# Cutting a step of an attention and expert kernel into four scoring and weighing parts instead of three

## The chip, the cores and the metric

One core of one Trainium2 chip runs the whole program. The time is the device time of one execution in microseconds; before the change three runs took 3867.73, 3869.16 and 3869.77 us, median 3869.16.

## What is computed

Inputs are 8 images of 64 x 64 positions with 64 channels and 8 texts of 128 rows with 64 channels. The reference, cut to what matters:

```python
h = tokens(x)                       # batch norm, 3x3 depthwise convolution, linear layer: (8, 4096, 64)
h = concatenate([h, txt], axis=1)   # (8, 4224, 64)
h = h + attention(layernorm(h))     # one head of 64, softmax(Q K^T / 8 + bias) V,
                                    # bias = sum of beta[n] * cos(2 pi |i - j| / T[n])
h = h + ffn(layernorm(h))           # 16 experts, the best 2 of each row, softmax of their two logits:
                                    # y = x + sum of weight * (relu(x w1 + b1) w2 + b2)
                                    # layernorm(y) * gamma + beta
```

## The kernel before

**Tiling.** A batch has 4224 rows, that is 33 key tiles of 128 (TILES) or 11 chunks of 384 query rows (CHUNKS). After a first stage that makes the tokens, the kernel goes through 88 steps (8 batches of 11 chunks). Step n does the attention of query chunk n over all 33 key tiles of its batch. In its gaps it does other chunks' work: it prepares the queries of chunk n+1 and their softmax shift, the keys and values of chunk n+11, the gate of chunk n-2, the expert blocks of an earlier batch, and the mixing of expert rows of a still earlier one. A last stage drains the experts of the last batch.

**A step on TensorE** (function step at L1331). It first makes the queries of the next chunk (L1190). Then for each key tile t it issues score (L1234, L1235): two matmuls into one of three score buffers. ScalarE turns the scores into probabilities (exponential, L1001) in a ring of 12 slots. At the end of each part of the step TensorE weighs that part's tiles (weigh, L1244): a unit is two tiles, whose matmuls go to the two halves of the accumulator's rows, and each tile counts two matmul instructions in the trace. The parts are the stretches between the entries of CUTS (L615): 12, 12 and 9 tiles. The order is written out by hand; each engine's instructions run in the order in which they are written, and semaphores tie the engines together.

**The tops.** For the shift of the next chunk's softmax TensorE also computes the next chunk's scores in 25 pieces (top, L1211), at the tiles listed in TOPS_AT, and VectorE reduces each to a maximum (reduce, L1498). There are two buffers, so top k waits until reduce k-2 is through. Tops and reduces are numbered from 0 here: top 10 belongs to tile 15, top 13 to tile 19, top 16 to tile 23 and top 19 to tile 26.

**What else is placed by CUTS.** LAST_TOP (L618) holds the number of the last top of each part, and VectorE's step (L1679) hangs on it: behind the first of these come shift_of_y, moments_z_of and shift_of_x; behind the second choose (the two best experts, L1545 to L1558), shift_of_z (L1461) and mix (the weighted sum of the fetched expert rows and its moments, L1632 to L1640); two reduces later keys_low (L1482). SPLIT_AT and LOGITS_AT (L619) place the gate's turn (L1260) and its logits (L1266) on TensorE. The turn of the new keys (L1185) comes behind the second part's weighing. On ScalarE, copy_split and normalise_y come behind the last tile of the first part, normalise_x (L1012) and normalise_again (L1054, it writes y, on which mix builds) behind the last of the second; keys_high (L985, L986) and exp_gap (L1036) follow at KEYS_AT and RATIO_AT (L620).

**What is not placed by CUTS.** The three stages of each expert block (turn L1288, first product L1296, second product L1305) are spread evenly over the tiles by spots (L671), with ScalarE's copy (L1040) and relu (L1046) and VectorE's add_bias (L1618) between them; blocks_at (L644) says which step has how many, and the first step of a batch builds its table on VectorE (L1588 to L1609). GpSimd issues, in each step, the gather of expert rows for mix (L907), the roots of the variances (L879, L883, L914), finish_rows (L921 to L925; its first multiplication frees y), the copy of values (L867) and the scatter (L895).

Of the kernel before, what the change touches and what calls it, by code (L numbers as in the profile page):

```python
# [30 lines left out]
TILES = SEQ // P  # L31
# [425 lines left out]
def fuse(nc, d, weights, residual, mean, rstd, eye, scratch, out):  # L457
# [10 lines left out]
    with ExitStack() as ctx:  # L468
# [143 lines left out]
        block = ctx.enter_context(nc.Block())  # L612


        CUTS = (0, 12, 24, TILES)  # L615
        TOPS_AT = (2, 3, 4, 6, 7, 8, 10, 11, 12, 13, 15, 16, 17, 19, 20, 22, 23, 24, 25, 26, 27, 29, 30, 31, 32)
        assert len(TOPS_AT) == MAXES
        LAST_TOP = [sum(1 for t in TOPS_AT if t < cut) - 1 for cut in CUTS[1:]]  # L618
        SPLIT_AT, LOGITS_AT, RANK_AT = CUTS[1] - 1, CUTS[1] + 2, TILES - 1  # L619
        KEYS_AT, RATIO_AT = CUTS[2] + 1, CUTS[2] + 2  # L620
        X_OPS, Z_OPS, CHOOSE_OPS, PLACE_OPS, TABLE_OPS, MIX_OPS = 7, 7, 16, 5, 13, 13
# [357 lines left out]
        def _(act):  # L979
# [62 lines left out]
            def relu(k, n):  # L1042
                at = 2 * HIDDEN + 2 * CH
                act.wait_ge(S["hid_done"], k + 1)
                act.wait_ge(S["o_ready"], n)
                nc.scalar.activation(hidden, ps_block[:, 0:BLOCK], ACT.Relu,  # L1046
                                     bias=w_in[:, k % LOADS, at:at + 1]).then_inc(S["relu_done"], 1)
# [10 lines left out]
            def normalise_y(n):  # L1058
                act.wait_ge(S["y_shift"], n + 1)
                for t in range(NT):  # L1060
                    ins = nc.scalar.activation(y[:, t, :], y[:, t, :], ACT.Identity,
                                               bias=shift_y[:, t:t + 1], scale=rstd_y[:, t:t + 1])
                ins.then_inc(S["y_normed"], 1)
# [16 lines left out]
            def step(n):  # L1080
# [4 lines left out]
                for t in range(TILES):  # L1085
# [3 lines left out]
                    for what, k in spot.get(t, ()):  # L1089
                        if what == 0:  # L1090
                            copy_block(k)
                        elif what == 1:
                            relu(k, n)
                    if t == CUTS[1] - 1:
                        if rc is not None:
                            copy_split(rc)
                        if cp is not None:
                            normalise_y(cp)
                    if t == CUTS[2] - 1:
                        if prep:  # L1100
# [72 lines left out]
        def _(pe):  # L1173
# [14 lines left out]
            def queries(r):  # L1188
                p, c = parity(r)
                nc.tensor.matmul(misc[0:CH + 1, 0:CHUNK], w_query[:],  # L1190
                                 keys2[:, p * SEQ + c * CHUNK:p * SEQ + (c + 1) * CHUNK].bitcast(F32),
                                 start=True, stop=True).then_inc(S["g_ready"], 1)
# [138 lines left out]
            def step(n):  # L1331
                prep, nxt, spot = n + CHUNKS < STEPS, n + 1 < STEPS, spots(n)
                rc = r_chunk(n)
                if nxt:
# [4 lines left out]
                    queries(n + 1)  # L1339
                for a, z in zip(CUTS, CUTS[1:]):  # L1340
                    for t in range(a, z):
# [408 lines left out]
def early_fusion(nc, d, out):  # L1750
    with ExitStack() as ctx:
        def sb(name, shape, dt=F32):
            return ctx.enter_context(nc.sbuf_tensor(name, shape, dt))

        residual = sb("residual", [P, ALL_TILES, CH])
        mean = sb("mean", [P, ALL_TILES])
        rstd = sb("rstd", [P, ALL_TILES])
        eye = sb("eye", [P, P])
        weights = AttentionWeights(nc, ctx)
        scratch = Scratch(nc, ctx)  # L1760
        tokenise(nc, d, weights, residual, mean, rstd, eye, scratch)
        fuse(nc, d, weights, residual, mean, rstd, eye, scratch, out)
# [17 lines left out]
```

## Time and profile before

| | before |
|---|---|
| median of 3 runs | 3869.16 us (3867.73 to 3869.77) |
| profiled execution | 3870.23 us, span of its instructions 3868.2 us |
| TensorE matmul busy | 3443.1 us, 89% |
| VectorE busy | 2714.0 us, 70% |
| ScalarE busy | 2195.4 us, 57% |
| GpSimd busy | 1503.3 us, 39% |
| mean granted TensorE clock | 0.931 |

The steps begin at 320 us and end at about 3560 us. Matmuls are pipelined: one starts before the one ahead of it has ended, so the distance between two starts tells what an instruction costs, and a wait shows as a distance that is longer than usual. In the timeline a line can hold several instructions of one kind ("x24"): its first figure is the start of the first, its second the time from there to the end of the last.

### The profile page before, as it was taken

How to read it: one execution, taken by the hardware profiler on the slowest of the kernel's cores; microseconds unless marked ns; L12 is line 12 of the kernel's file. 1: busy time of each engine (PE TensorE's matmuls, PEld its weight loads, DVE VectorE, ACT ScalarE, POOL GpSimd, SP SyncE). 2: the span in 40 equal slices, each digit the busy share in tenths (PEclk: the TensorE clock that was granted, in tenths of full speed). 3: DMA queues.
4: the chain of work that ended last, by engine and by line, in shares of the span. 5: the costliest groups of instructions: out<-in, count | busy, mean ns of one | idle time of the engine just before them, and what ended most of it. 6: DMA issues, size and time to landing. Idle time of an engine off the chain costs nothing.

```text
span 3868.2 us, 67692 instructions
## 1 busy us (share of the span) xinstructions
PE 3443.1 (89%) x19831; PEld 2513.8 (65%) x19831; DVE 2714.0 (70%) x8359; ACT 2195.4 (57%) x5364; POOL 1503.3 (39%) x1788
## 2 busy tenths in 40 slices
PE   2329999999999999999999999999999999999550
PEld 1225666677777777777777777677777777777450
DVE  6866677676667777777777777777777777676344
ACT  1124555556556666666666666666666665666342
POOL 0010222222123544445454444445444453434557
PEclk6658999999999999999999999999999999999555
DMA  6633454333332222222222222222222222333351
GB/s 219 226 117 101 158 162 145 106 100 111 95 112 59 71 72 70 60 66 74 71 57 71 72 73 64 67 67 74 68 63 72 67 74 57 83 81 81 106 148 35
DMA packets 275367, 355.27 MB, mean 92 GB/s; under 512 B 91900, under 2 KB 256268, under 8 KB 273164
## 3 DMA queue, kind: packets, MB, share of 16 engines
q1 hardware_dynamic: 232952, 251.75, 23.4%
q0 software_dynamic: 33792, 51.97, 5.0%
q10 hardware_dynamic: 8256, 47.22, 3.2%
q8 instruction: 161, 2.64, 0.3%
q14 instruction: 206, 1.69, 0.2%
HBM read 278.60 MB, written 185.43 MB: 120 GB/s over the span
## 4 chain that ended last, share of the span: by engine, by line
PE 82%; DVE 4%; issue 2%; POOL 2%; ACT 1%; DMA 1%; SPq 0%; ACTq 0%; DVEq 0%; POOLq 0%
PE turned L1244 26%; PE tops L1211 15%; PE scores L1234 12%; PE scores L1235 12%; PE ps_block L1305 4%; PE ps_block L1296 2%; PE ps_block L1288 2%; PE tops L1253 2%; DVE maxima L1498 2%; PE tops L1218 2%; PE turned L1190 1%; PE turned L1185 1%; POOL probs L961 1%; POOL fetched L961 1%; PE turned L1260 1%
## 5 line engine op out<-in xcount | busy, mean ns | idle before, releaser
L1001 ACT ACTIVATE probs<-scores 128x384 f32<-128x384 f32 x2904 | 1363.4, 490 | 895.5 <-PE scores L1235 823.0
L1498 DVE TENSOR_REDUCE maxima<-tops 128x1 f32<-128x512 f32 x2112 | 1379.7, 686 | 536.1 <-PE tops L1211 515.3
L1234 PE MATMUL scores<-query,keys 100*128 100x384 f32 x2904 | 1025.1, 353 | 1.3
L1244 PE MATMUL turned<-probs,values 128*64 128x384 f32 x5808 | 1023.2, 491 | 0.0
L1211 PE MATMUL tops<-keys,next_q 100*128 100x512 f32 (+1 forms) x2376 | 970.5, 422 | 18.9 <-DVE maxima L1498 17.3
L1235 PE MATMUL scores<-query,keys 128*128 128x384 f32 x2904 | 986.2, 340 | 0.0
L895 POOL DMA_INDIRECT expert_rows<-split,places x528 | 517.3, 980 | 872.9 <-DVE split L1537 687.9
L1244 PEld LDWEIGHTS turned<-probs,values 128*64 128x64 f32 x5808 | 405.5, 137 | 471.7 <-issue 420.3
L1235 PEld LDWEIGHTS scores<-query,keys 128*128 128x128 f32 x2904 | 548.7, 189 | 101.2 <-issue 0.3
L1234 PEld LDWEIGHTS scores<-query,keys 100*128 100x128 f32 x2904 | 552.7, 190 | 26.9 <-issue 17.1
L1211 PEld LDWEIGHTS tops<-keys,next_q 100*128 100x128 f32 x2376 | 440.0, 191 | 151.6 <-DVE maxima L1498 77.4
L907 POOL DMA_INDIRECT fetched<-expert_out,places x384 | 372.8, 971 | 108.8 <-issue 108.8
L867 POOL COPY values<-normed 128x189 f32<-128x189 f32 x77 | 26.2, 341 | 587.2 <-ACT normed L1012 587.2
L914 POOL TENSOR_TENSOR rstd_y<-var_y,half 128x3 f32<-128x3 f32 x88 | 76.1, 865 | 333.8 <-DVE var_y L1640 333.6
L1305 PEld LDWEIGHTS ps_block<-w_in,summed 128*128 128x128 f32 x1344 | 190.2, 191 | 10.7 <-ACT summed L1046 1.0
L1305 PE MATMUL ps_block<-w_in,summed 128*128 128x64 f32 x1344 | 190.6, 264 | 0.0
L1511 DVE TENSOR_TENSOR query<-next_q,tops 1x384 fp32r<-1x384 f32 x88 | 48.0, 546 | 191.3 <-PE tops L1218 191.3
L341 DVE SCALAR_TENSOR_TENSOR conv<-padded,taps,conv 128x1024 f32<-128x1024 f32 x128 | 161.0, 1333 | 0.0
L1046 ACT ACTIVATE summed<-ps_block,w_in 128x256 f32<-128x256 f32 x336 | 158.6, 472 | 0.0
L990 ACT ACTIVATE next_q<-turned,b_query 65x384 fp32r<-65x384 f32 x88 | 50.8, 577 | 169.9 <-PE turned L1190 169.9
L1296 PE MATMUL ps_block<-block_t,w_in 128*128 128x256 f32 x672 | 137.6, 286 | 3.1
L1005 ACT ACTIVATE summed<-turned 128x384 f32<-128x384 f32 x88 | 43.1, 490 | 168.6 <-PE turned L1244 168.6
(175 smaller groups left out, 3888.0 us busy)
## 6 DMA issues: line engine op xcount, KB each, us to landing
w_in<-expert_weights SPq DMA_DIRECT2D x336, 192.5 KB
rows_in<-expert_rows SPq DMA_DIRECT2D x336, 128.0 KB
expert_out<-rows_out SPq DMA_DIRECT2D x384, 64.0 KB
keys<-expert_weights ACTq DMA_DIRECT2D x48, 192.5 KB, 3.2
expert_rows<-split,places POOLq DMA_INDIRECT x528
out<-result SPq DMA_DIRECT2D x88, 96.0 KB, 2.2
fetched<-expert_out,places POOLq DMA_INDIRECT x456
probs<-expert_rows SPq DMA_DIRECT2D x48, 128.0 KB, 2.7
```

Source lines behind the costliest of these rows:

```text
L341: ins = nc.vector.scalar_tensor_tensor(out=acc, in0=window, scalar=taps[:, k:k + 1], in1=acc, op0=ALU.mult, op1=ALU.add)
L895: nc.gpsimd.indirect_dma_start(scratch.x[b % 2], bass.IndirectOffsetOnAxis(places[:, n % RING, k, t:t + 1], 0), split[:, n % 2, t, :].bitc ...
L907: nc.gpsimd.indirect_dma_start(fetched[:, k, t, :], None, scratch.y[b % 2], bass.IndirectOffsetOnAxis(places[:, n % RING, k, t:t + 1], 0)) ...
L1001: nc.scalar.activation(probs[:, i, :], scores[t % SCORES][:, 0:CHUNK], ACT.Exp).then_inc(S["p_done"], 1)
L1046: nc.scalar.activation(hidden, ps_block[:, 0:BLOCK], ACT.Relu, bias=w_in[:, k % LOADS, at:at + 1]).then_inc(S["relu_done"], 1)
L1211: mm = nc.tensor.matmul(tops[k % 2][:, to:to + w], next_q[0:E1, r % 2, t * P:(t + 1) * P], keys1[0:E1, p * SEQ + a:p * SEQ + a + w], start ...
L1234: nc.tensor.matmul(to, keys1[0:E1, cols], query1[0:E1, at], start=True, stop=False)
L1235: nc.tensor.matmul(to, keys2[:, cols], query2[:, at], start=False, stop=True).then_inc(S["s_done"], 1)
L1244: mm = nc.tensor.matmul(acc[i * CH:(i + 1) * CH, 0:CHUNK], values[:, p, t, :], probs[:, t % P_SLOTS, :], start=(u == 0), stop=(t >= TILES ...
L1296: mm = nc.tensor.matmul(ps_block[:, 0:BLOCK], w_in[:, slot, part * HIDDEN:(part + 1) * HIDDEN].bitcast(F32R), block_t[:], start=part == 0, ...
L1305: mm = nc.tensor.matmul(ps_block[:, h * CH:(h + 1) * CH], hidden[:, h * P:(h + 1) * P], w_in[:, k % LOADS, at:at + CH], start=True, stop=True)
L1498: ins = nc.vector.tensor_reduce(maxima[:, t, j:j + 1], tops[k % 2][:, :], AX.X, ALU.max)
```

## The change

CUTS gets four entries' worth of parts: 8, 8, 8 and 9 tiles. All names that are made from CUTS[1], CUTS[2] and the first two entries of LAST_TOP take the new values with it. TOPS_AT, RANK_AT, spots and the ring of 12 slots stay.

```diff
@@ -612,7 +612,7 @@
         block = ctx.enter_context(nc.Block())
 
 
-        CUTS = (0, 12, 24, TILES)
+        CUTS = (0, 8, 16, 24, TILES)
         TOPS_AT = (2, 3, 4, 6, 7, 8, 10, 11, 12, 13, 15, 16, 17, 19, 20, 22, 23, 24, 25, 26, 27, 29, 30, 31, 32)
         assert len(TOPS_AT) == MAXES
         LAST_TOP = [sum(1 for t in TOPS_AT if t < cut) - 1 for cut in CUTS[1:]]
```

| | before | after |
|---|---|---|
| CUTS[1], CUTS[2] | 12, 24 | 8, 16 |
| LAST_TOP | 7, 16, 24 | 4, 10, 16, 24 |
| SPLIT_AT, LOGITS_AT | 11, 14 | 7, 10 |
| KEYS_AT, RATIO_AT | 25, 26 | 17, 18 |

## Rows read from the trace of the kernel before

**Rows 1.** The chain of work that ended last, shares of the span by engine

```profile
PE 82%; DVE 4%; issue 2%; POOL 2%; ACT 1%; DMA 1%; SPq 0%; ACTq 0%; DVEq 0%; POOLq 0%
```

**Rows 2.** Stretches: length; busy PE, PEld, DVE, ACT, POOL; clock; DMA share, GB/s

```profile
809.00:3176.00 2367.00, 2352.98 (x13934) 1732.58 (x13934) 1752.57 (x5683) 1516.90 (x3767) 1008.24 (x1220) 1.00 0.27 74
...
3604.00:3868.00 264.00, 90.29 (x388) 77.36 (x388) 102.08 (x492) 87.02 (x241) 168.41 (x177) 0.50 0.40 102
```

**Rows 3.** Timeline of TensorE, around weighing: start, us, engine, line, operation, tiles, count

```profile
2020.19 4.09 PE L1244 MATMUL turned<-probs,values 128*64 128x384 f32 x24
2024.21 0.50 PE L1211 MATMUL tops<-keys,next_q 100*128 100x512 f32 x1
...
2024.72 0.34 PE L1235 MATMUL scores<-query,keys 128*128 128x384 f32 x1
2024.90 0.40 PE L1211 MATMUL tops<-keys,next_q 100*128 100x512 f32 x1
...
2031.89 0.33 PE L1235 MATMUL scores<-query,keys 128*128 128x384 f32 x1
2032.16 4.09 PE L1244 MATMUL turned<-probs,values 128*64 128x384 f32 x24
...
2044.39 3.44 PE L1244 MATMUL turned<-probs,values 128*64 128x384 f32 x18
```

**Rows 4.** Timeline of TensorE in a four-block step, tiles 23 to 28

```profile
2181.66 0.39 PE L1211 MATMUL tops<-keys,next_q 100*128 100x512 f32 x1
...
2188.10 0.34 PE L1235 MATMUL scores<-query,keys 128*128 128x384 f32 x1
2188.36 0.50 PE L1211 MATMUL tops<-keys,next_q 100*128 100x512 f32 x1
...
2189.06 0.38 PE L1288 MATMUL ps_block<-eye,rows_in 128*128 128x128 f32 x2
2189.19 0.47 PE L1211 MATMUL tops<-keys,next_q 100*128 100x512 f32 x1
...
2190.10 0.34 PE L1235 MATMUL scores<-query,keys 128*128 128x384 f32 x1
2190.57 0.47 PE L1296 MATMUL ps_block<-block_t,w_in 128*128 128x256 f32 x2
```

**Rows 5.** Timeline of VectorE in the same four-block step: choose, mix, reduce 17 and 18

```profile
2183.04 0.20 DVE L1545 TENSOR_TENSOR biased<-turned,gate_bias 128x48 f32<-128x48 f32 x1
...
2185.26 1.38 DVE L1632 SCALAR_TENSOR_TENSOR y<-fetched,weight,y 128x64 f32<-128x64 f32 x6
...
2187.62 1.28 DVE L1498 TENSOR_REDUCE maxima<-tops 128x1 f32<-128x512 f32 x2
```

**Rows 6.** Timeline of TensorE in a five-block step: its start, top 16, top 19

```profile
2199.20 0.81 PE L1190 MATMUL turned<-keys,w_query 128*65 128x384 f32 x2
...
2219.56 0.39 PE L1211 MATMUL tops<-keys,next_q 100*128 100x512 f32 x1
...
2226.01 0.55 PE L1305 MATMUL ps_block<-w_in,summed 128*128 128x64 f32 x4
2226.38 0.50 PE L1211 MATMUL tops<-keys,next_q 100*128 100x512 f32 x1
```

**Rows 7.** Timeline of VectorE in the five-block step (in brackets: idle, releaser)

```profile
2223.28 1.39 DVE L1632 SCALAR_TENSOR_TENSOR y<-fetched,weight,y 128x64 f32<-128x64 f32 x6 [0.20 <-ACT y L1054]
...
2225.64 1.28 DVE L1498 TENSOR_REDUCE maxima<-tops 128x1 f32<-128x512 f32 x2
```

**Rows 8.** Timeline of ScalarE in the five-block step, the second normalisation

```profile
2222.07 1.10 ACT L1054 ACTIVATE y<-residual,mean,rstd 128x64 f32<-128x64 f32 x3
```

**Rows 9.** Timeline of TensorE in a batch's first step, top 5 at tile 8

```profile
2017.56 0.50 PE L1211 MATMUL tops<-keys,next_q 100*128 100x512 f32 x1 [1.19 <-DVE maxima L1498]
```

**Rows 10.** Timeline of GpSimd in the five-block step: last gather, first multiplication

```profile
2212.31 0.95 POOL L907 DMA_INDIRECT fetched<-expert_out,places  x1 [0.30 <-issue]
2214.16 0.59 POOL L921 TENSOR_TENSOR result<-y,gamma 128x192 f32<-128x192 f32 x1
```

## The prediction

> **What bounds the kernel now.** I read the chain that ended last first: 82% of the span is TensorE's own work, 4% VectorE's [rows 1]. Then the stretches, for where TensorE is not full. In the steps (809 to 3176 us) it is busy 2352.98 of 2367 us at a granted clock of 1.00, its 2.4 GHz level; the stage behind the steps runs at 0.50 (1.2 GHz) and two thirds empty [rows 2]. The change touches only the 88 steps. There TensorE has some 14 us in 2367 to win (0.6%, about 19 over all steps), and whatever it must do or wait for in addition counts in full. So I went on to the timeline of single steps, engine by engine, for two things: what a change from scoring to weighing costs TensorE, and what is late when TensorE does wait.
>
> A tile is two score matmuls 0.18 us apart, about 0.35 us; tops (some 0.25 each) and the three stages of each expert block lie in between. By the formulas of blocks_at a batch has one first step (with the expert table), then six steps of five blocks and four of four. Of the 88 steps 13 have no blocks yet, 7 are first steps, 10 have blocks but no mix, 48 have mix and prep (29 with five blocks, 19 with four), and 10 at the end have mix but no prep.
>
> **The change, part by part.** (a) One more break per step. The weighing itself stays: 6+6+5 units become 4+4+4+5, 17 both times, as 9 tiles take five units in either kernel. What is added is one more change of stream, which the rows price in three places [rows 3]. Into it: from a last score matmul to the first weighing matmul 0.27 us (2031.89 to 2032.16), from a score to a top 0.18 (2024.72 to 2024.90): 0.09 more. Inside: 24 weighing matmuls last 4.09 us and 18 last 3.44; two tiles run side by side, so these are 12 slots and 10, (4.09 - 3.44) / 2 = 0.325 each. From their start to the next work the 24 take 4.02 us (2020.19 to 2024.21), and 12 x 0.325 = 3.90 leaves 0.12. Behind it: the top that follows weighing lasts 0.50, one that follows a score 0.40: 0.10 more. Together 0.31 us on an engine with no slack: 88 x 0.31 = 27.3 us. With a block stage ahead of either it may be less; I keep 0.25 and 0.35 as ends.
>
> By a rule of the Trainium skill ("TensorE: Matmul & The Clock Gate", section "Step-by-step: what each phase is for") the next tile's weights are loaded while this tile's matmul runs, so a change of stream should cost nothing. By that rule the sum would be 27 us lower; here the rows do not agree with it.
>
> (b) What hangs on CUTS moves. Positions are written as CUTS[1] and CUTS[2], which now are 8 and 16, not 12 and 24. So the gate's turn goes from tile 11 to 7 and its logits from 14 to 10; VectorE's moments and shifts from behind reduce 7 to behind reduce 4; choose, shift_of_z and mix from behind reduce 16 (tile 23) to behind reduce 10 (tile 15); the turn of the new keys from ahead of tile 24 to ahead of tile 16, with ScalarE's normalisations before it and the key copies after. No operation is added. The place that matters is VectorE's run of choose and mix: reductions queue behind it on VectorE, TensorE's tops wait for the reductions (two buffers), and it is covered by the weighing of the same part. That cover shrinks from six units to four: 4 slots, 1.30 us.
>
> In a four-block step top 16 starts at 2181.66 and top 19 at 2188.36, 6.70 us later; TensorE was ready at 2188.10 + 0.18 = 2188.28, so it waits 0.08 [rows 4]. What it waits for is VectorE: choose from 2183.04, mix from 2185.26 without a gap, reduce 17 only at 2187.62, some 0.7 us long [rows 5]. So this cover is exactly used up. In the changed kernel the same chain runs from top 10 to top 13, at tiles 15 to 19. VectorE still needs 6.70. TensorE needs 6.62 - 1.30, plus 0.35 as tile 18 has no top and is scored in between, plus about 0.2 for the block turn that now falls at tile 17 (0.13 to the next work in rows 4, and the slower matmul behind it): 5.9. It waits 0.8, and the top after a wait is 0.10 slower (0.50, not 0.40): 0.9, less the 0.18 that it pays today, 0.72. Times 19 steps, 13.7 us.
>
> In a five-block step the stretch is 6.82 us and TensorE's own work fills it, as four matmuls of a block end just then [rows 6]. VectorE is a hair ahead (reduce 17 from 2225.64) and would be 0.2 further, had mix not waited for ScalarE [rows 7], whose second normalisation [rows 8] stood behind a block's relu at tile 23; at tile 15 no relu stands. VectorE then needs 6.55, TensorE 6.82 - 1.30 + 0.35 + 0.08 (top 10 follows a block turn) = 5.95: 0.6 + 0.1 = 0.7 us, times 29 is 20.3 us. The last ten steps, same chain without the keys' turn, I price alike: 10 x 0.7 = 7. Without mix the chain is 2.4 us shorter (2185.26 to 2187.62) and no wait arises.
>
> (c) What goes away. In the four-block step TensorE stands from 2190.10 to 2190.57 instead of 0.18 at tile 28 [rows 4], as ScalarE is behind after the key copies; with the matmuls around it I put that at 0.45. In the changed kernel this block stage falls at tile 20, behind the new wait, and ScalarE has caught up. Taken back in 23 steps: 10.4 us (ends 0 and 14).
>
> (d) First steps. TensorE idles 1.19 us for VectorE at tile 8 [rows 9]; there the new weighing lies, so that wait goes. But the two later pieces of the table then fall into the eight tiles ahead of choose and make its run later still. Between -1.3 and +2 us a step; the sign is open, and I take +0.6: 7 x 0.6 = 4 us.
>
> (e) GpSimd. The moved steps ask earlier for what it delivers. In the step that begins at 2199.20 [rows 6] its last gather is issued by 2213.26, 14.1 us in, and the multiplication that frees y for ScalarE's second normalisation ends at 2214.75, 15.5 us in [rows 10]. In the new order top 10 comes at about 13.7: top 16 is at 20.4 now, less eight tiles (2.8), six tops (1.5), two units (1.3) and some four block stages (1.1). The second normalisation, 2.5 us behind top 16 today and 2.2 without the relu, would start at 15.9 and mix at 17.1. I take the cost at nothing, with 0.4 us to spare; where that is gone, each 0.5 us is 58 x 0.5 = 29 us. When the gather lands no row shows: not before 14.1, and by 24.1, where mix began after a wait for ScalarE alone. I take it near the first, as GpSimd runs on at once.
>
> Sum: 27.3 + 13.7 + 20.3 + 7 - 10.4 + 4 = 61.9 us. The profiled execution took 3870.23 us (span 3868.2), 1.1 above the median of 3869.16, so 3932 there is 3931 as a median; I round to 3930.
>
> **The rivals.** *Mix waits for GpSimd.* The gather or the freeing of y is later than taken, by 0.5 to 1 us in each of 58 steps: 3960 to 3990. For it, the small margin; against it, GpSimd's early work starts from the step's beginning in both kernels. *The break is free.* Weights are loaded ahead, the slots overlap, only the waits count: 3930 - 27 = 3903. Against it, rows 3. It is what the skill's rule gives. *The wait does not come.* VectorE's run is hidden after all, as TensorE has more between tiles 16 and 19 than I count: 27 - 10 + 0 to 4, so 3887, and down to 3872 if most of today's idle goes too. *Breathers, on the other side.* Each weighing lets VectorE and ScalarE catch up, and four do it better than three: today's idle (19 us) and the slow restarts behind it (some 10) vanish, and the break lies in what was a wait. Place: tiles 8 and 24. Price -29 plus what is left of the break, 3841 to 3858. It decides from the point where choose and mix are through before TensorE's 5.9 us, which rows 5 miss by 0.8. *It doesn't do what it says* is not open: the part loop and the positions all read CUTS.
>
> **How the numbers follow.** Forecast 0.70 (3900 to 3960), GpSimd 0.08, free break 0.08, no wait 0.09 (some of it near 3872), breathers 0.05. Unknowns inside the forecast: break (-5, +4), waits 0.2 either way in 58 steps (12), lag taken back (-4, +10), first steps (-13, +10). The range goes down to 3885 for the case without the wait and up to 3965. Some 0.2% is about what a measurement of this kernel can tell from no change, here 3861.4 to 3876.9. Faster holds the breathers, 0.05; the same the low end of "no wait" and what lies between it and the breathers, 0.08; slower 0.87.
>
> **What would show it.** Weighing four times a step with 0.31 around the added one; a top at tile 19 that waits 0.6 to 0.8 us for a reduce in steps with mix and hardly any in steps without; no wait at tile 28 in four-block steps; mix starting right behind choose, not at a DMA. Steps of five blocks about 1.0 us longer, of four about 0.6, the first thirteen about 0.3. It is wrong if tile 19 does not wait, if ScalarE or GpSimd holds up mix, or if steps without blocks keep their length.

## The result, and the profile after

The changed kernel takes 3944.49 us (median of 4 runs, 3942.28 to 3947.55) against 3869.15 (4 runs) before: ratio 1.0195, 95% interval 1.0181 to 1.021, so 75.3 us more. The profiled execution has a span of 3945.5 us, 77.3 more than before, at a mean granted clock of 0.937 (0.931).

The chain of work that ended last on the page of the changed kernel answers to [rows 1]:

```profile
PE 74%; DVE 12%; issue 4%; POOL 2%; ACT 1%; DMA 1%; SPq 0%; ACTq 0%; DVEq 0%; POOLq 0%
```

TensorE has lost eight points of the chain and VectorE has won eight. The view of waits (engine, line, releaser: us in total, times, longest) says where, for TensorE over the steps; first the changed kernel:

```profile
PE tops L1211 <- DVE maxima L1498: 58.0, 85, 2.2
```

and the same view before:

```profile
PE tops L1211 <- DVE maxima L1498: 13.9, 28, 1.6
```

So 44 of the 77 us are one kind of wait: a top for a reduce. In every one of the 48 steps with mix and prep it is top 13 that waits, 0.53 us on average with five blocks and 0.99 with four, and no top 13 waits in a step without mix. The timeline shows it in a four-block step that begins at 2194.01 us; TensorE from top 10, at tile 15, to tile 20 ([rows 4] is the same work in its old place):

```profile
2207.50 0.40 PE L1211 MATMUL tops<-keys,next_q 100*128 100x512 f32 x1
...
2208.57 2.80 PE L1244 MATMUL turned<-probs,values 128*64 128x384 f32 x16
...
2213.22 0.34 PE L1235 MATMUL scores<-query,keys 128*128 128x384 f32 x1
2214.55 0.50 PE L1211 MATMUL tops<-keys,next_q 100*128 100x512 f32 x1 [0.99 <-DVE maxima L1498]
...
2215.24 0.41 PE L1211 MATMUL tops<-keys,next_q 100*128 100x512 f32 x1
...
2215.66 0.34 PE L1235 MATMUL scores<-query,keys 128*128 128x384 f32 x1
2215.84 0.40 PE L1296 MATMUL ps_block<-block_t,w_in 128*128 128x256 f32 x2
```

Top 13 starts 7.05 us behind top 10 (2207.50 to 2214.55). TensorE was ready at 2213.22 + 0.18 = 2213.40, which is 5.90 behind. The last two rows are the score of tile 20 and the block stage behind it, which started 0.47 us after its score in the old order and starts 0.18 after it now. VectorE in the same stretch, to be set beside [rows 5]:

```profile
2208.89 0.20 DVE L1545 TENSOR_TENSOR biased<-turned,gate_bias 128x48 f32<-128x48 f32 x1
...
2210.55 0.67 DVE L1556 TENSOR_TENSOR is_best<-iota,where_f 128x48 f32<-128x48 f32 x2
...
2211.39 0.16 DVE L1461 SCALAR_TENSOR_TENSOR mean<-moments_z,rstd 128x3 f32<-128x3 f32 x1
2211.46 1.39 DVE L1632 SCALAR_TENSOR_TENSOR y<-fetched,weight,y 128x64 f32<-128x64 f32 x6
...
2213.82 1.28 DVE L1498 TENSOR_REDUCE maxima<-tops 128x1 f32<-128x512 f32 x2
```

From choose to mix it takes 2.57 us (2208.89 to 2211.46); before it took 2.22 (2183.04 to 2185.26). From mix to the reduce it is 2.36 in both. The 0.35 is in one line, is_best. Before, in the four-block step of [rows 5], and then in the five-block step of [rows 7], it was

```profile
2184.70 0.33 DVE L1556 TENSOR_TENSOR is_best<-iota,where_f 128x48 f32<-128x48 f32 x2
...
2222.27 0.49 DVE L1556 TENSOR_TENSOR is_best<-iota,where_f 128x48 f32<-128x48 f32 x2
```

What is new beside it in the four-block step is GpSimd, whose timeline in the changed kernel reads:

```profile
2208.96 0.58 POOL L921 TENSOR_TENSOR result<-y,gamma 128x192 f32<-128x192 f32 x1
2209.62 0.59 POOL L923 TENSOR_TENSOR result<-result,beta 128x192 f32<-128x192 f32 x1
2210.29 0.59 POOL L925 TENSOR_TENSOR result<-result,residual 128x192 f32<-128x192 f32 x1
2210.83 0.34 POOL L867 COPY values<-normed 128x189 f32<-128x189 f32 x1
```

The last addition and the copy cover 2210.29 to 2211.17, and is_best runs from 2210.55 to 2211.22. In the old four-block step GpSimd's additions lie long before, and the copy is done by 2184.32 (from 2183.98, 0.34 long), ahead of is_best. In the old five-block step the copy alone (from 2222.24, 0.34 long) already ran beside is_best. Over the 48 steps is_best takes 0.33 us with four blocks and 0.49 with five before, and 0.68 and 0.62 after. The group for is_best in the view by lines, over the whole execution (busy us, mean ns of one), before and then after:

```profile
L1556 DVE TENSOR_TENSOR is_best<-iota,where_f 128x48 f32<-128x48 f32 x176 | 34.4, 236 | 3.1
```

```profile
L1556 DVE TENSOR_TENSOR is_best<-iota,where_f 128x48 f32<-128x48 f32 x176 | 43.9, 289 | 3.1
```

Step by step (from start to start of the queries, L1190; single figures are medians), the span's 77.3 us lie here:

| steps | forecast per step | measured per step | measured sum |
|---|---|---|---|
| first 13 (no blocks) | +0.31 | +0.21 | 2.8 |
| 10 with blocks, no mix | +0.31 five blocks, -0.14 four | +0.34, +0.18 | 2.8 |
| 7 first steps | +0.9 | -0.8 to +2.5 | 9.5 |
| 29 five-block with mix | +1.01 | +1.07 | 31.0 |
| 19 four-block with mix | +0.58 | +1.09 | 20.8 |
| last 10, and the end | +1.0 | +1.0 to +1.25 | 12.1 |
| ahead of the steps | 0 | | -1.7 |

### The profile page after: what moved, and what is told of

It is laid out like the page before. It is cut to its first block, busy times and chain, and to the rows that moved or that the text cites. A ratio compares the mean times of both kernels' runs of the same rounds, so it can differ in the third digit from the quotient of the medians.

```text
span 3945.5 us, 67692 instructions
## 1 busy us (share of the span) xinstructions
PE 3480.5 (88%) x19831; PEld 2512.2 (64%) x19831; DVE 2742.6 (70%) x8359; ACT 2206.3 (56%) x5364; POOL 1498.9 (38%) x1788
## 4 chain that ended last, share of the span: by engine, by line
PE 74%; DVE 12%; issue 4%; POOL 2%; ACT 1%; DMA 1%; SPq 0%; ACTq 0%; DVEq 0%; POOLq 0%
PE turned L1244 21%; PE tops L1211 14%; PE scores L1234 11%; PE scores L1235 11%; DVE maxima L1498 3%; PE ps_block L1305 3%; PE ps_block L1296 2%; DVE y L1632 2%; PE tops L1253 2%; PE ps_block L1288 2%; PE tops L1218 2%; PE turned L1190 1%; DVE is_best L1556 1%; DVE where L1550 1%; POOL probs L961 1%
## 5 line engine op out<-in xcount | busy, mean ns | idle before, releaser
L1244 PE MATMUL turned<-probs,values 128*64 128x384 f32 x5808 | 1043.5, 493 | 0.0
L1244 PEld LDWEIGHTS turned<-probs,values 128*64 128x64 f32 x5808 | 397.6, 137 | 458.7 <-issue 395.2
L290 PE MATMUL ps_l<-lin_both,conv 128*128 128x128 f32 x256 | 41.6, 334 | 107.6 <-DVE residual L353 107.3
```

Source lines behind the costliest of these rows:

```text
L1244: mm = nc.tensor.matmul(acc[i * CH:(i + 1) * CH, 0:CHUNK], values[:, p, t, :], probs[:, t % P_SLOTS, :], start=(u == 0), stop=(t >= TILES ...
```

## The experiments

Theory: two costs, an added break and a mix whose cover is too short, the second larger than forecast because choose now collides with GpSimd. Rivals: the break carries the loss (or costs nothing at all), or the new places of gate, keys and normalisations do. Each ratio is to the kernel before as it was timed beside that run (3869.40 us for the first four runs, 3867.72 for the last four).

**The break alone.** On the kernel before, only the parts of TensorE's step change; everything that hangs on CUTS stays.

```diff
+        PARTS = (0, 6, 12, 24, TILES)
-                for a, z in zip(CUTS, CUTS[1:]):
+                for a, z in zip(PARTS, PARTS[1:]):
```

> The kernel before, with its first part of 12 tiles weighed in two halves of 6 (parts 6, 6, 12, 9) and everything else where it stood at 12 and 24. One more break a step, and choose and mix keep their cover of six units. Theory (a break costs 0.31 us, the rest of the loss is the shorter cover): 27 us more than before, 3896 us, up to 3902 if a break costs 0.38; no wait at tile 19. Rival 'the break is free': 3869, within 8 us. Rival 'the break is all of the loss': 3944.

3874.29 us, ratio 1.0013 (1.0003 to 1.0023): only +4.9. Yet the steps with mix and prep are longer by 0.33 on average with five blocks and 0.31 with four, so there the break is priced as forecast. Elsewhere it costs less or is given back: steps of six blocks near the end pay 0.02 to 0.06, the first 13 steps keep their length, and the seven first steps together are 13.4 us shorter. TensorE in a first step, around the added weighing:

```profile
2018.33 2.16 PE L1245 MATMUL turned<-probs,values 128*64 128x384 f32 x12
...
2021.51 0.34 PE L1236 MATMUL scores<-query,keys 128*128 128x384 f32 x1
2021.77 0.50 PE L1212 MATMUL tops<-keys,next_q 100*128 100x512 f32 x1
```

Top 5, which idled 1.19 us for VectorE in [rows 9], follows its score 0.26 behind. In the first 13 steps the wait that it replaces stood, in the kernel before, at top 4 (tile 7), which starts 0.51 us behind its score in the step read (TensorE's timeline):

```profile
498.24 0.50 PE L1211 MATMUL tops<-keys,next_q 100*128 100x512 f32 x1 [0.17 <-DVE maxima L1498]
```

Where VectorE is late a break is work in place of a wait; where it is not, the break costs a third of a microsecond in most steps (why it is nearly free with six blocks was not traced). The rule of the Trainium skill weighed ahead of the result ("TensorE: Matmul & The Clock Gate", "Step-by-step: what each phase is for") has the next weights loaded while a matmul runs. Read as a free break, it does not agree with the 0.31 to 0.33 of the steps with mix, and the measurement decides.

**Mix later.** The changed kernel, with mix moved from behind reduce 10 to behind reduce 16, into the third weighing:

```diff
-                        if cc is not None:
-                            mix(cc)
+                    if k == LAST_TOP[2] and cc is not None:
+                        mix(cc)
```

> The changed kernel with mix moved from behind reduce 10 to behind reduce 16, so that choose (2.3 us) is covered by the second part's four units and mix (2.4 us) by the third's. No instruction is added or left out. Theory (VectorE's run of choose and mix is longer than one cover of four units): the wait of 0.7 to 1.2 us at tile 19 goes in 58 steps, 45 to 60 us less than the changed kernel, 3885 to 3900. Rival 'tops are late for another reason (ScalarE's key copies, GpSimd)': above 3930.

3877.46 us, ratio to before 1.0022 (1.0012 to 1.0032): 67 us of the 75.3 are gone, more than expected. TensorE's wait for reduces is below that of the kernel before:

```profile
PE tops L1211 <- DVE maxima L1498: 5.8, 22, 0.5
```

In its timeline top 13 follows the score ahead of it at the usual distance, 0.18 us:

```profile
2186.24 0.34 PE L1235 MATMUL scores<-query,keys 128*128 128x384 f32 x1
2186.42 0.40 PE L1211 MATMUL tops<-keys,next_q 100*128 100x512 f32 x1
```

Against before, five-block steps are now +0.34 and four-block +0.17, near the price of the break, less some of the lag at tile 28, and the first steps are 9.9 us shorter in sum where the change had made them 9.5 longer. is_best is as slow as in the changed kernel there (mean 296 ns), but without mix behind it the run of choose fits under the four units. Gate, keys and normalisations keep their new places in this run, and the 48 steps pay no more than the break, so those places are not the loss. The loss is mix, in its place.

**GpSimd out of choose's way.** The changed kernel; of finish_rows only the first multiplication, which frees y, stays ahead, and its two additions and the copy of values come behind the roots of the variances of y (root_y):

```diff
+            def finish_rest(n):
+                full, to = [P, NT, CH], result[:, n % 2]
...
-                if prep:
-                    copy_values(m + CHUNKS)
                 if c_chunk(m) is not None:
                     root_y(c_chunk(m))
+                if m and c_chunk(m - 1) is not None:
+                    finish_rest(c_chunk(m - 1))
+                if prep:
+                    copy_values(m + CHUNKS)
```

> The changed kernel with three of GpSimd's instructions a step moved behind its root of y's variance: the last two of finish_rows and the copy of the values. In the changed kernel they run at the same time as VectorE's two is_best instructions, which take 0.67 us there and 0.33 in the four-block step of the kernel before. If GpSimd's work at the same time is what makes them slow, is_best falls back to about 0.35, top 13 comes 0.2 to 0.35 us earlier in 58 steps, and the time falls by 10 to 18 us to 3927 to 3935, unless the moved work slows another VectorE instruction by as much. Rival 'is_best is slow for its place in VectorE's order': no change, 3944.

3924.91 us, ratio to before 1.0146 (1.0129 to 1.0163): 19.6 less than the changed kernel, a little over the upper end. No work of VectorE was touched, and this is its is_best (timeline):

```profile
2199.91 0.33 DVE L1562 TENSOR_TENSOR is_best<-iota,where_f 128x48 f32<-128x48 f32 x2
```

with GpSimd's beta addition now well behind it, and top 13 waiting 0.64 where it waited 0.99:

```profile
2203.82 0.60 POOL L926 TENSOR_TENSOR result<-result,beta 128x192 f32<-128x192 f32 x1
```

```profile
2203.56 0.50 PE L1217 MATMUL tops<-keys,next_q 100*128 100x512 f32 x1 [0.64 <-DVE maxima L1504]
```

The wait is 0.35 shorter, the time that is_best lost. Four-block steps go from +1.09 to +0.76, five-block ones from +1.07 to +0.90, and the first steps from 9.5 to -0.8 us in sum. So GpSimd's work beside choose is about a quarter of the loss (19.6 of 75.3), and the short cover remains. In the two profiles, whose spans lie 25.9 us apart, 11.7 us of it are in the 48 steps with mix and prep and 10.3 in the first steps. There is_best is as fast in both; what GpSimd's second addition meets in the changed kernel, in four of the seven, is the subtraction of the two best logits, which takes 0.52 us in the step that begins at 2037.89 and 0.14 in the same step with GpSimd moved:

```profile
2054.28 0.52 DVE L1553 TENSOR_TENSOR gap<-best 128x3 f32<-128x3 f32 x1
```

Most of the 10.3 is not this 0.4 us in four steps but five falls of the clock that are gone (last section); that these too belong to the collision is not shown.

**A longer cover.** On the kernel before, four parts in which choose and mix have a weighing of 12 tiles:

```diff
-        CUTS = (0, 12, 24, TILES)
+        CUTS = (0, 8, 20, 28, TILES)
```

> Four parts of 8, 12, 8 and 5 tiles: one more break than before as in the changed kernel, first cut at 8 as there, but the part behind which choose and mix stand is 12 tiles long again, so six units cover them. Theory (short cover): no wait for a reduce behind that part, about 27 to 33 us for the break less some 10 for the wait of four-block steps that goes: 3885 to 3897 us. Rival 'mix, asked for earlier, waits for GpSimd or ScalarE': not told apart by this run alone, as mix comes later here. Rival 'four parts are slow in themselves': 3940 to 3948.

3912.62 us, ratio 1.0112 (1.0095 to 1.0129): 32 less than the change, but 16 above the range. The wait behind mix is gone:

```profile
PE tops L1211 <- DVE maxima L1498: 8.5, 29, 0.5
```

What the expectation missed seems to be ScalarE. All kinds of steps but the first steps and the last lose more than a break (five blocks +0.79, four +0.47, the first 13 +0.59). In a five-block step the key copies stand ahead of the probabilities of tiles that TensorE needs at once; ScalarE's timeline, then TensorE's:

```profile
2248.30 0.48 ACT L985 ACTIVATE keys<-turned 64x384 fp32r<-64x384 f32 x1
...
2249.31 0.87 ACT L1001 ACTIVATE probs<-scores 128x384 f32<-128x384 f32 x2
```

```profile
2249.43 0.39 PE L1211 MATMUL tops<-keys,next_q 100*128 100x512 f32 x1
2249.85 0.44 PE L1234 MATMUL scores<-query,keys 100*128 100x384 f32 x1
2250.13 0.34 PE L1235 MATMUL scores<-query,keys 128*128 128x384 f32 x1
2250.52 0.50 PE L1211 MATMUL tops<-keys,next_q 100*128 100x512 f32 x1
```

From top to score it takes 0.42 us instead of some 0.23, from the first score matmul to the second 0.28 instead of 0.18, to the next top 0.39 instead of 0.18. I read this as score buffers that come free late; no run moved the copies in this arrangement, so it is not shown. This run shows that the mix wait can be covered, not that four parts are then as cheap as three.

**What the traces suggested for the kernel before.** Its two idle places, tile 8 of the first steps [rows 9] and tile 28 of the four-block steps [rows 4], were taken one by one. First a break at tile 6 in the first steps alone:

```diff
-                for a, z in zip(CUTS, CUTS[1:]):
+                parts = (0, 6, *CUTS[1:]) if any(first_step(b) == n for b in range(BATCH)) else CUTS
+                for a, z in zip(parts, parts[1:]):
```

> The kernel before, with the first part weighed as 6 and 6 tiles in the seven first steps of a batch alone. The theory from the run with that break in every step: in ordinary steps the break costs 0.33 us and hides nothing, in first steps it hides VectorE's table work and leaves 1.3 to 3.1 us. So some 13 us less than before, 3854 to 3858. Rival (the first steps gained there for another reason, as a clock that stayed up or a shifted neighbour): 3866 to 3872.

3853.35 us, ratio 0.9963 (0.9949 to 0.9976): -14.4, of which the first steps make 13.4; the other steps keep their length. Then the key copies one tile earlier on ScalarE:

```diff
-        KEYS_AT, RATIO_AT = CUTS[2] + 1, CUTS[2] + 2
+        KEYS_AT, RATIO_AT = CUTS[2], CUTS[2] + 2
```

> The kernel before, with ScalarE's two key copies issued ahead of the exponential of tile 24 instead of tile 25. ScalarE is idle just then (2.97 us in the four-block step read), and the keys' turn is through. If those copies are what leaves ScalarE late at tile 28, the wait there goes: 0.45 us in 23 four-block steps and up to 0.6 in the 13 without blocks, 12 to 18 us less, 3851 to 3858. Rival (the wait at tile 28 comes from the block's copy, or from reduces): no change, 3866 to 3872.

3849.46 us, ratio 0.9953 (0.9939 to 0.9966): -18.3. In four-block steps (-0.41 each) the block stage at tile 28 follows its score 0.17 us behind, not 0.47 as in [rows 4]:

```profile
2177.00 0.34 PE L1235 MATMUL scores<-query,keys 128*128 128x384 f32 x1
2177.17 0.44 PE L1296 MATMUL ps_block<-block_t,w_in 128*128 128x256 f32 x2
```

The first 13 steps are some 0.54 shorter each; five-block steps with mix don't change. The five runs took 3847.2 to 3854.2 us, and the profiled one is near the upper end (3853.97): in six of its seven first steps the granted clock falls to 0.50 behind the wait at tile 8 (in one of seven in the kernel before), and these steps are 4.2 us longer in sum. So the size of this gain may change from one execution to the next.

Both together, on the kernel before:

> The two edits together, on the kernel before. They touch different steps and different waits, so the gains should add: 25 to 31 us less than before, 3838 to 3845. If one takes what the other frees, 3850 or more.

3834.87 us, ratio 0.9914 (0.99 to 0.9927): -32.9, the sum of the two (-14.4 - 18.3 = -32.7) and 3 us below the expected range. That it adds up so well is in part chance: the break also takes away the wait at tile 8 behind which the clock fell with the key copies alone, and no first step has a fall here. This is faster than both kernels. Its chain:

```profile
PE 85%; DVE 3%; POOL 2%; issue 2%; DMA 1%; ACT 1%; SPq 0%; ACTq 0%; POOLq 0%; DVEq 0%
```

**Four parts, mended.** The changed kernel with the late mix and the earlier key copies:

```diff
-        KEYS_AT, RATIO_AT = CUTS[2] + 1, CUTS[2] + 2
+        KEYS_AT, RATIO_AT = CUTS[2], CUTS[2] + 2
-                        if cc is not None:
-                            mix(cc)
+                    if k == LAST_TOP[2] and cc is not None:
+                        mix(cc)
```

> The changed kernel with mix behind the third part and the key copies one tile earlier (ahead of tile 16's exponential). With the waits for mix and for ScalarE gone, four parts should differ from three by the price of one break: the kernel with mix late took 3877; less 8 to 15 us for the key copies, 3862 to 3870. Above the kernel with both edits on three parts by 20 to 30 us. Rival (four parts lose elsewhere): 3875 or more.

3871.43 us, ratio 1.0009 (1.0 to 1.0018), just above the range and 36.6 above the version before it. Against its own kernel before it is +3.7, where the late mix alone was +8.1, so the earlier copies gain here too, by some 4 us, but less than the 8 to 15 expected: four-block steps go from +0.17 to -0.15, the first 13 from +0.19 to -0.21, and five-block steps from +0.34 to +0.66. In these a block's second product waits for a relu that stands behind the copies, a wait that the run with the late mix does not have; TensorE's waits:

```profile
PE ps_block L1305 <- ACT summed L1046: 7.1, 35, 0.2
```

One step of it on TensorE, and on ScalarE (second key copy and relu, with one tile's probabilities between them):

```profile
2218.41 0.66 PE L1305 MATMUL ps_block<-w_in,summed 128*128 128x64 f32 x4 [0.20 <-ACT summed L1046]
```

```profile
2216.99 0.48 ACT L986 ACTIVATE keys<-turned 64x384 fp32r<-64x384 f32 x1
...
2217.89 0.47 ACT L1046 ACTIVATE summed<-ps_block,w_in 128x256 f32<-128x256 f32 x1
```

A place that cost the five-block steps of three parts nothing costs those of four 0.3 us, since another block stage lies there. Fewer than three parts were not tried.

## Why the prediction was right, and where it was not

The sign, the main mechanism and the range held: 3944.49 against 3930 in 3885 to 3965. Its steps:

- **(a) The break, 0.31.** Measured alone 0.31 to 0.33 in steps with mix, and in the changed kernel +0.34 in five-block steps without mix. But 88 x 0.31 took no account of waits that a break can replace: with the break alone the first 13 steps paid nothing and the first steps gained. In the changed kernel the first 13 paid 0.21; there the wait at top 4 stays, as the break comes behind it, and the lag behind the key copies moves from tile 28 to tiles 19 to 22 and shrinks by some 0.1. By itself the added break, at tile 6, cost 4.9 us, not 27.3.
- **(b) Five-block steps, 0.7 on top of the break.** Total +1.07 against 1.01, in part by luck. Inside, VectorE took 6.76 us from top 10 to top 13 (forecast 6.55; is_best took 0.64 there, 0.49 before), so top 13 started 1.14 us behind the block's matmuls where it took 0.37 in the old order [rows 6], 0.77 late and not 0.6. But the 0.1 for a slower top did not come on top, as the top at this place lasted 0.50 in the old order too [rows 6]. TensorE's rows:

```profile
2246.30 0.48 PE L1211 MATMUL tops<-keys,next_q 100*128 100x512 f32 x1
...
2251.92 0.58 PE L1305 MATMUL ps_block<-w_in,summed 128*128 128x64 f32 x4
2253.06 0.50 PE L1211 MATMUL tops<-keys,next_q 100*128 100x512 f32 x1 [0.55 <-DVE maxima L1498]
```

- **(b) Four-block steps: the term that was mis-sized.** TensorE's side was 5.90 us, forecast 5.9. "VectorE still needs 6.70" failed: it needed 7.05, because is_best doubled from 0.33 to 0.67 beside GpSimd's second addition and copy. The run with GpSimd moved gave that 0.35 back. Part (e) did ask what GpSimd delivers and when, but not what its arithmetic does to VectorE while it runs beside it.
- **(c) The lag at tile 28, 0.45 back.** It went in steps with mix, as forecast: the wait at tile 19 covers ScalarE's key copies. The sum there is then 0.31 for the break and 1.15 (2213.40 to 2214.55) + 0.10 for the wait, less 0.09 for the old wait at tile 26 and 0.40 for the lag: 1.07, and this step is 1.06 longer than before. The forecast took off 0.18 and 0.45; of the 0.18 only the wait went, while top 19 is as slow as before (0.50). But the term was taken for 23 steps, and in the four four-block steps without mix no wait covers the copies. There the lag only moves, from tile 28 to the score behind top 14, and these steps came out at +0.18 where I had -0.14. TensorE in one of them, then ScalarE:

```profile
867.48 0.39 PE L1211 MATMUL tops<-keys,next_q 100*128 100x512 f32 x1
...
868.13 0.34 PE L1235 MATMUL scores<-query,keys 128*128 128x384 f32 x1
```

```profile
866.80 0.48 ACT L986 ACTIVATE keys<-turned 64x384 fp32r<-64x384 f32 x1
867.31 0.49 ACT L1001 ACTIVATE probs<-scores 128x384 f32<-128x384 f32 x1
```

From top to second score matmul it is 0.65 us; in the step with mix shown first it is 0.42 there (2215.24 to 2215.66).

- **(d) First steps, +0.6 on top of the break.** Summed +9.5 against about 6.4, but made of other things: one at -0.8, one at +0.3, five between +1.7 and +2.5. The wait at tile 8 went, as forecast; 0.47 us came at top 8 and, in the six with mix, 1.47 to 2.16 at top 13. In the five the clock fell as well, told below.
- **(e) GpSimd, nothing.** Held. In the four-block step above the freeing multiplication ended at 2209.54 (15.5 us into the step), ScalarE's second normalisation began at 2209.66, and mix at 2211.46, 17.45 in and right behind shift_of_z, with no wait for a gather.

The rivals: a mix that waits for GpSimd did not come. The free break is refuted in the steps with mix and prep. "The wait does not come" is refuted by a waiting top 13 in all 48 of them. The breathers were real at one of their two places: a break just ahead of tile 8, at tile 6, saves 13.4 us in the first steps by itself. It is a gain of the size of the idle time found there, not of 29 us, and the mix wait hid it in the changed kernel.

Of what was to be seen, "four-block steps about 0.6" failed (1.09), and so did "the first thirteen about 0.3" (0.21). The wait at tile 19 was to be 0.6 to 0.8 us and was 0.53 with five blocks and 0.99 with four. "Hardly any in steps without" held: none.

## What to carry to other kernels

A cover is spent by more than its own length: when a stretch of work is moved to an earlier place, list every engine's work that will then run beside it, and price the two-input operations of VectorE again where GpSimd's arithmetic reaches them. A break in a stream pays where the engine would otherwise idle and costs where it would not, so put it in those steps alone: here that, with one copy a tile earlier, gained 33 us where the same break in every step lost. And a place that is right for one arrangement (the key copies) has to be looked at again in another, since a different neighbour stands there.

## What the runs showed of the hardware

**VectorE beside GpSimd.** Two is_best of 128x48 take 0.33 us alone, 0.49 beside a copy on GpSimd and 0.67 beside a 128x192 addition and the copy. The subtraction of 128x3 in the first steps, from 2054.28 with 0.52, ends as the addition beside it does (from 2054.20, 0.59 long): an operation on three numbers a row lasted until GpSimd's had ended. The means of is_best over the execution were 236 ns before, 289 in the changed kernel and, with GpSimd's work moved away, in the view by lines:

```profile
L1562 DVE TENSOR_TENSOR is_best<-iota,where_f 128x48 f32<-128x48 f32 x176 | 28.8, 204 | 3.1
```

The multiplications of mix, beside which GpSimd does no arithmetic in the steps shown, took 280 ns in all three. The Trainium skill ("SBUF — State Buffer", section "Who interferes with whom") says that a VectorE instruction with two inputs in SBUF contends with a GpSimd instruction that reads SBUF, and that the port pair which they share is an exclusive lock. The inputs of is_best and of the subtraction are in SBUF, and the trace agrees: 0.33 against 0.67 us, 0.14 against 0.52. By the 0.34 that is_best is worth in four-block steps, times 19, the sum ahead of the result would have been 6 us higher (an estimate).

**The clock after a wait.** In the changed kernel's first step that begins at 2037.89 TensorE idles 1.85 us at top 13:

```profile
2058.69 0.50 PE L1211 MATMUL tops<-keys,next_q 100*128 100x512 f32 x1 [1.85 <-DVE maxima L1498]
```

The view of stretches (columns as in [rows 2]) around it:

```profile
2056.00:2059.40 3.40, 1.55 (x9) 1.12 (x8) 3.26 (x15) 2.26 (x6) 0.86 (x1) 1.00 0.36 100
2059.50:2062.90 3.40, 3.40 (x12) 3.02 (x11) 2.07 (x4) 2.08 (x5) 0.00 (x0) 0.50 0.00 0
2063.00:2066.40 3.40, 3.40 (x20) 1.48 (x19) 0.69 (x1) 0.59 (x2) 0.00 (x0) 1.00 0.13 39
```

Behind a stretch in which TensorE was busy 1.55 of 3.40 us the granted clock is 0.50 (1.2 GHz): 12 matmul instructions fall into 3.40 us, and 20 into the next 3.40 at 1.00 (2.4 GHz). That is some 8 / 20 x 3.4 = 1.4 us lost, which agrees with the steps: five first steps with such a stretch are 1.7 to 2.5 us longer than before, the one without (the step with a wait of 1.88) 0.3. With GpSimd moved, no first step had a fall, though one waited 2.19 us. In the kernel before, waits of 1.11 to 1.57 us at tile 8 were followed by a fall in one first step of seven, and with the earlier key copies waits of 1.14 to 1.58 by falls in six. So the wait's length alone does not decide, and what does was not settled. In the three profiles with a break at tile 6 of the first steps, where that wait is gone, no first step has a fall.
